# Attention's projections: all ahead of the attention in split words, or pair by pair inside it in whole fp32

**Profiler page.** The page is one execution under the profiler, slowest core; times in us unless marked ns, Lnnn a source line. Parts: engine busy times, 40 slices in busy tenths (PEclk is TensorE's granted clock), DMA queues, the critical chain, the costliest instruction groups (busy, mean ns, idle before and its releaser), DMA issues.

```text
span 669.8 us, 11613 instructions
## 1 busy us (share of the span) xinstructions
PE 477.1 (71%) x3088; PEld 355.6 (53%) x3089; DVE 343.1 (51%) x1022; ACT 207.3 (31%) x610; POOL 371.2 (55%) x324
## 2 busy tenths in 40 slices
PE   3988887495758483813037698989999999999502
PEld 3986555262526252401013386778777877787302
DVE  6857897473557553620011364555555555555216
ACT  3535652050314140100000054444543444444200
POOL 6630102727272737477710057888888888888800
PEclk9997995675577656766569899999999999999755
DMA  6258130352035315533447147888788888884055
GB/s 203 77 193 284 26 120 15 86 191 84 22 87 191 84 36 151 177 90 90 130 138 181 52 72 131 141 139 144 139 142 141 138 142 143 140 142 98 2 177 214
DMA packets 64792, 82.94 MB, mean 124 GB/s; under 512 B 14272, under 2 KB 53824, under 8 KB 64756
## 3 DMA queue, kind: packets, MB, share of 16 engines
q1 hardware_dynamic: 37556, 54.51, 26.7%
q0 software_dynamic: 27200, 27.98, 24.3%
HBM read 42.67 MB, written 43.93 MB: 129 GB/s over the span
## 4 chain that ended last, share of the span: by engine, by line
issue 25%; PE 23%; DVE 15%; another core or an unknown queue 14%; DMA 11%; POOL 7%; ACT 3%; POOLq 1%; SPq 1%; DVEq 0%; ACTq 0%
DMA sums<-ysb,tin 8%; POOL sums L382 6%; PE ps L800 3%; PE ps L875 3%; DMA fin<-sums 3%; PE ps L975 2%; PE ps L854 2%; PE ps L908 2%; PE ps L965 2%; DVE prob L588 2%; PE ps L918 2%; DVE rden L614 1%; PE ps L849 1%; PE ps L1039 1%
## 5 line engine op out<-in xcount | busy, mean ns | idle before, releaser
L382 POOL DMA_INDIRECT sums<-ysb,tin x132 | 204.9, 1552 | 95.0 <-ACT ysb L501 58.0
L362 POOL DMA_INDIRECT slots<-xr,dest x128 | 127.3, 995 | 55.9 <-issue 36.8
L1039 PE MATMUL ps<-w_all,hts 128*128 x528 | 136.7, 381 | 8.3 <-DVE act_t L759 4.5
L1039 PEld LDWEIGHTS ps<-w_all,hts 128*128 128x128 f32 x528 | 99.1, 190 | 25.7 <-issue 12.5
L750 DVE COPY hts<-ps 128x256 f32<-128x256 f32 x132 | 55.9, 424 | 70.8 <-PE ps L1030 54.4
L1053 PE MATMUL ps<-w_all,ats 128*128 x264 | 84.5, 403 | 0.0
L501 ACT ACTIVATE ysb<-ps 128x256 f32<-128x256 f32 x132 | 50.6, 384 | 108.9 <-DMA sums<-ysb,tin 103.0
L357 POOL TENSOR_TENSOR rstd<-ve,cst 100x1 f32<-100x1 f32 x16 | 9.1, 572 | 95.8 <-DVE ve L605 95.8
L759 DVE SCALAR_TENSOR_TENSOR act_t<-opened_t,tin,ps 128x128 f32<-128x128 f32 x132 | 45.9, 348 | 21.0 <-DVE opened_t L754 13.4
L875 PE MATMUL ps<-cst,prob 100*100 100x100 f32 x256 | 40.0, 303 | 23.3 <-issue 12.9
L1030 PE MATMUL ps<-cst,tin 128*128 128x128 f32 x264 | 50.8, 275 | 2.5 <-issue 1.9
(11 more groups left out here) (155 smaller groups left out, 684.3 us busy)
## 6 DMA issues: line engine op xcount, KB each, us to landing
tin<-slots SPq DMA_DIRECT2D x132, 144.5 KB
w_all<-w_exp SPq DMA_DIRECT2D x3, 2304.0 KB, 8.5
fin<-sums SPq DMA_DIRECT2D x12, 400.0 KB
slots<-pad SPq DMA_DIRECT2D x33, 144.5 KB, 2.2
sums<-pad SPq DMA_DIRECT2D x2, 1664.0 KB, 8.6
w_all<-w_exp SPq DMA_DIRECT2D x1, 2688.0 KB, 12.4
sums<-ysb,tin POOLq DMA_INDIRECT x132
slots<-xr,dest POOLq DMA_INDIRECT x128
```

The source lines that it names most:

```text
L362: pool.indirect_dma_start(slots[:], bass.IndirectOffsetOnAxis(ap=dest[:, B % XR, r:r + 1], axis=0), xr[:, B % XR, :], None).then_inc(rows_ ...
L382: pool.indirect_dma_start(sums[j % NSUM][:], bass.IndirectOffsetOnAxis(ap=tin[:, j % RING, ID:ID + 1].bitcast(U32), axis=0), ysb[:, j % YR ...
L1039: last = t.matmul(ps[:, 2 + s % 2, 0:2 * FI].rearrange("p (t n) -> p t n", t=2), hts[:, s % 2, k, :], w[:, k], start=(k == 0), stop=(k == ...
```

**Timings so far.**

| | us |
|---|---|
| median of 3 runs | 670.53 (664.83 to 672.86) |
| profiled execution | 671.59 |
| its span | 669.8 |
| PE busy | 477.1 (71%) |
| DVE busy | 343.1 (51%) |
| ACT busy | 207.3 (31%) |
| POOL busy | 371.2 (55%) |
| mean granted TensorE clock | 0.818 of full speed |

**Task.**

```python
x = x + xattn(layernorm(x), ctx, ctx, Wq, bq, Wk, bk, Wv, bv, Wo, bo)   # 16 heads of 16, causal
h = layernorm(x)
scores = sigmoid(h @ gate_w.T)                      # 32 experts
tki = top8 of (scores + gate_bias) within the best 4 of 8 groups
tkw = 2.5 * scores[tki] / sum(scores[tki])
routed = sum over the 8 of tkw * ((silu(h @ gate_e) * (h @ up_e)) @ down_e)
shared = (silu(h @ sg.T) * (h @ su.T)) @ sd.T
x = x + routed + shared
```

**Patch.** The block of projections ahead of the attention is gone. Pair 0 is projected first; the keys, queries and values of pair p+1 are projected inside the iterations of pair p, as plain fp32 matmuls, two batches wide, and held for one pair. ScalarE does the normalising and all evictions of the projections. The value bias is folded with the output bias into one row (`bias_row`). Of the 32 experts' weights 22 are loaded at the start and 10 after the attention. The routing of pair k comes in iteration 2k+5 (before: 2k+6), its destinations in 2k+6 (before: 2k+7), and the scatters of batch B-4 follow the scale of batch B (before: B-5). `xr` holds all 16 batches.

```diff
-XR = 8
+XR = NB
+XN = 12
+EARLY = 22
...
+            rows_load(2)
+            rows_load(3)
+            sp.dma_start(rb_o[:], row_bias[1:2, :].to_broadcast([S, D])).then_inc(bias_in, 16)
+            sp.dma_start(bv[:], row_bias[0].rearrange("(k p) -> p k", p=P), allow_slow_non_contiguous=True).then_inc(bias_v_in, 16)
+            sp.dma_start(wo[:], w_attn[:, 3, :, :]).then_inc(weight_in[3], 16)
+            for g in range(1, NG):
+                context_load(g)
...
+            for first in range(0, EARLY, EARLY // 2):
+                experts_load(first, first + EARLY // 2)
...
+            for g in range(NG):
                 sp.wait_ge(x1_ready, BG * (g + 1))
                 sp.dma_start(of_group(sums[0], g), x_all[:, g * BG:(g + 1) * BG, :]).then_inc(x1_out, 16)
+
+            sp.wait_ge(pv_psum, NB)
+            sp.wait_ge(score_psum, NB)
+            sp.wait_ge(v_psum, NP)
+            experts_load(EARLY, NE)
...
+            biased(0)
+            biased(1)
+            for B in range(NB):
+                scale_of(B)
+                if B in (0, 1):
+                    biased(2 + B)
+                if B >= 4:
+                    rows_to_experts(B - 4)
+            for B in range(NB - 4, NB):
...
+            def normalised(p):
+                a.wait_ge(nmr_ready, p // 2 + 1)
+                if p >= XN // 2:
+                    a.wait_ge(xt_psum, p - XN // 2 + 1)
+                for B in (2 * p, 2 * p + 1):
+                    a.activation(xn[:, B % XN, :], x_all[:, B, :], ACT.Identity, bias=nmr[:, B:B + 1],
+                                 scale=rstd[:, B:B + 1]).then_inc(xn_ready, 1)
+
+            def xt_out(p, bank):
+                a.wait_ge(xt_psum, p + 1)
+                a.activation(h_all[:, :, p * PB:(p + 1) * PB], ps[:, bank, 0:KC * PB].rearrange("p (k t) -> p k t", k=KC),
+                             ACT.Copy).then_inc(xt_ready, 1)
+
+            def keys_out(p, bank):
+
+                a.wait_ge(k_psum, p + 1)
+                if p:
+                    a.wait_ge(score_psum, 2 * p)
                 for m in range(KC):
...
+                    for t in range(2):
+                        a.activation(k_s[:, m, t, :], ps[:, bank, m * PB:(m + 1) * PB], ACT.Identity, bias=bias_k[:, t, m:m + 1],
+                                     scale=parity[:, t:t + 1]).then_inc(k_ready, 1)
+
+            def queries_out(p, bank):
+                a.wait_ge(q_psum, p + 1)
                 for m in range(KC):
...
+                    a.activation(q_s[:, m, :], ps[:, bank, m * PB:(m + 1) * PB], ACT.Identity,
+                                 bias=cb[:, 0, m:m + 1]).then_inc(q_ready, 1)
+
+            def values_out(p, bank):
+                a.wait_ge(v_psum, p + 1)
+                if p:
+                    a.wait_ge(pv_psum, 2 * p)
+                a.activation(v_s[:].rearrange("p b (n a d) -> p (b n) a d", a=4, d=DH)[:, :, 0::3, :],
+                             ps[0:S, bank, :].rearrange("p (n t d) -> p n t d", t=2, d=DH), ACT.Copy).then_inc(v_ready, 1)
...
+            normalised(0)
+            a.wait_ge(bias_k_ready, 2)
+            keys_out(0, 5)
+            xt_out(0, 4)
+            values_out(0, 7)
+            queries_out(0, 6)
+            normalised(1)
+            xt_out(1, 4)
+            normalised(2)
+            xt_out(2, 5)
...
             for i in range(NB):
+                p = i // 2
                 exps(i, 0)
                 exps(i, 1)
+                if i >= 2 and i % 2 == 0:
+                    values_out(p, 5)
                 if i >= 4:
                     a.wait_ge(pt_psum, RG * i + 1)
                     tanh_of_logits(i - 4, 4, TG)
@@ -454,12 +469,24 @@
                 exps(i, 2)
                 turned_out(i, 1)
                 exps(i, 3)
+                if i == 0:
+                    normalised(3)
+                    xt_out(3, 6)
+                    normalised(4)
+                    xt_out(4, 7)
                 turned_out(i, 2)
                 turned_out(i, 3)
+                if i < 3:
+                    normalised(5 + i)
                 if i >= 2:
                     second_norm(i - 2)
                 if i >= 3:
                     rows_turned(i - 3)
+                if i % 2 == 0 and p + 1 < NP:
+                    keys_out(p + 1, 4)
+                    queries_out(p + 1, 5)
+                if i in (1, 3, 5):
+                    xt_out(5 + i // 2, 4)
...
+            for g in range(1, NG):
+                group_stats(g)
+                shift_group(g)
+            v.memset(run[:], 0.0).then_inc(run_ready, 1)
...
             for i in range(NB):
                 maximum(i)
                 differences(i)
+                if i == 0:
+                    row_of_biases()
                 if i >= 2:
                     residual(i - 2)
+                if i >= 5 and i % 2 == 1:
+                    route((i - 5) // 2)
                 if i >= 6 and i % 2 == 0:
-                    route(i // 2 - 3)
+                    v.wait_ge(pt_ready, RG * i + 2)
+                    positions_read((i - 6) // 2, 5)
+                    destinations((i - 6) // 2)
                 if i >= 2:
                     shift(i - 2)
                 if i >= 1:
-                    v.wait_ge(pv_psum, i)
-                    if i >= 7 and i % 2 == 1:
-                        positions_read((i - 7) // 2)
                     outputs_scaled(i - 1)
-                if i >= 7 and i % 2 == 1:
-                    destinations((i - 7) // 2)
...
-            def product(out, pairs):
-
-                n = 3 * len(pairs)
-                i = 0
-                for w_h, w_l, m_h, m_l in pairs:
-                    for w, m in ((w_h, m_h), (w_h, m_l), (w_l, m_h)):
-                        last = t.matmul(out, w, m, start=(i == 0), stop=(i == n - 1))
-                        i += 1
-                return last
...
+            def keys(p, bank):
                 for m in range(KC):
...
+                    for k in range(KC):
+                        last = t.matmul(ps[:, bank, m * PB:(m + 1) * PB], wa[:, 1, k, m * P:(m + 1) * P], ctx[:, k, p * PB:(p + 1) * PB],
+                                        start=(k == 0), stop=(k == KC - 1), skip_group_check=True)
+                last.then_inc(k_psum, 1)
...
+            def values_projected(p, bank):
+                for j in range(2):
+                    for k in range(KC):
+                        last = t.matmul(ps[0:S, bank, j * D:(j + 1) * D], ctx[:, k, p * PB + j * S:p * PB + (j + 1) * S], wa[:, 2, k, :],
+                                        start=(k == 0), stop=(k == KC - 1), skip_group_check=True)
+                last.then_inc(v_psum, 1)
...
+            keys(0, 5)
+            t.wait_ge(weight_in[2], 16)
+            values_projected(0, 7)
+            turn_input(0, 4)
+            t.wait_ge(weight_in[0], 16)
+            t.wait_ge(xt_ready, 1)
+            queries(0, 6)
             t.wait_ge(const_cast, 2)
-            t.wait_ge(weight_in[3], 16)
-            t.wait_ge(gate_in, 32)
-            t.wait_ge(k_odd_ready, KC * NG)
-            t.wait_ge(v_ready, NB)
-            t.wait_ge(q_ready, KC * NG)
-            t.wait_ge(pads_ready, 4 + NG)
-            scores(0)
-            for i in range(NB):
-                turn(i, 0)
-                turn(i, 1)
+            t.wait_ge(pads_ready, 5)
+            scores(0, 0)
+            turn_input(1, 4)
+            turn_input(2, 5)
+            t.wait_ge(v_ready, 1)
+
+            def iteration(p, e):
+                i = 2 * p + e
+                turn(p, e, 0)
+                turn(p, e, 1)
                 if i + 1 < NB:
-                    scores(i + 1)
-                turn(i, 2)
-                turn(i, 3)
+                    scores(p + e, 1 - e)
+                if i == 0:
+                    turn_input(3, 6)
+                    turn_input(4, 7)
+                    t.wait_ge(xt_ready, 5)
+                    t.wait_ge(weight_in[3], 16)
+                    t.wait_ge(bias_v_in, 16)
+                    for k in range(KC):
+                        last = t.matmul(ps[0:S, 7, 0:D], bv[:, k:k + 1].to_broadcast([P, S]), wo[:, k, :], start=(k == 0),
+                                        stop=(k == KC - 1), skip_group_check=True)
+                    last.then_inc(bias_psum, 1)
+                turn(p, e, 2)
+                turn(p, e, 3)
                 if i:
                     project(i - 1)
                 if i >= 3:
                     turn_rows(i - 3)
-                values(i)
...
+                if p + 1 == NP:
+                    pass
+                elif e == 0:
+                    t.wait_ge(pt_ready, RG * i + 3)
+                    keys(p + 1, 4)
+                    t.wait_ge(pt_ready, RG * i + 4)
+                    queries(p + 1, 5)
+                else:
+                    if p < 3:
+                        t.wait_ge(pt_ready, RG * i + 3)
+                        turn_input(5 + p, 4)
+                    t.wait_ge(pt_ready, RG * i + 4)
```

(152 more changed lines are left out.)

174 lines of the change are left out of this document (53 added, 121 removed).

**Outcome.** New time over old: 1.0294, so slower.

The changed kernel takes 690.0 us (median of 10 runs, 688.16 to 693.4) against 670.2 us (664.83 to 674.07, 10 runs) for the kernel before: a ratio of 1.0294, 95% interval 1.0257 to 1.033. It is slower, above the range that was given, where a gain was forecast.

A forecast was written before the change was run, and what follows sets the result against it. The prediction took the time up to the expert loop, which waits for GpSimd's last scatter, as what the change acts on; -24 +6 -8 +7 +8 = -11 us gave 659 us, range 638 to 683.

The forecast's parts named there:

- Routing one batch sooner saves one, -8 us.: From first scores to first scatter eight batches pass in 65.4 us; routing one batch sooner saves one, -8 us.
- In the scatter stage four pairs are still projected; most falls where TensorE waits anyway: +2 us each, +8.: Scatter stage: projecting four late pairs costs +2 us each, +8 us, mostly hidden in TensorE's waits.
- The strongest way to the other side: TensorE at low clock pays 10 us in each of four late pairs, 2 us per early batch: +54, not +15; 698 us.
- Scores sooner, -24 us: Start: scores could begin about 30 us sooner without the projection block, but VectorE's statistics of four groups come first: -24 us.
- the first batch, +6: First batch of attention: it pays for transposes and the bias row, +6 us (estimate).
- the early batches, +7 (+1 each): Early batches, before the scatters: busy VectorE hides most of the projections' cost, leaving +1 us a batch, +7 us.
- The experts do not change.: Expert loop, which starts once all rows are scattered: no change in its time was forecast.

**Why the prediction was wrong.**

The forecast was 659 us, a gain of 11 us; the changed kernel takes 690.0 us, 20 us more than the one before. The main cause is the routing, which the change puts one batch sooner while it still stands, on VectorE, ahead of the scaling of the attention outputs. GpSimd's scatters come in bursts of 16, one for each pair of batches, and there the routing waits for the tanh of the gate that ScalarE delivers only 2 us after a burst; its own 4.8 us then delay all that follows. With the routing moved behind the scaling, and nothing else, the changed kernel takes 664.5 us, 0.9956 of the kernel before (0.9915 to 0.9997), where it had been 1.0294.

Each half of the change was also run alone. The table gives the ratio to the kernel before and the sum of the first four gaps (a gap is the time from the start of the last scatter of one burst to the first of the next):

| | projections ahead of the attention | projections between the batches, and the rest of the change |
|---|---|---|
| routing as before | 1; 53.2 us | 1.0127 (1.0085 to 1.0168); 67.2 us |
| routing one batch sooner | 1.0218 (1.0131 to 1.0306); 66.9 us | 1.0294 (1.0257 to 1.033); 81.8 us |

By the ratios the sooner routing costs some 11 to 15 of the 20 us, and the rest of the change some 5 to 9, where -3 us had been forecast for it (estimates from differences of the ratios; the intervals of the two kernels with the sooner routing overlap, so the 5 is not clear of the noise). In the first four gaps each of the two adds 14 to 15 us. So the routing is the larger part of the loss, but not all of it; the changed kernel comes down to 0.9956 because the sooner routing behind the outputs is better than the old order too: with the projections ahead it gives 0.9938.

In the profiled executions the time to the first addition into the sums, where the expert loop takes over, grew by 21.2 us (389.6 to 410.8):

| part | forecast | measured |
|---|---|---|
| first scatter | -19 | -12.7 |
| first four gaps (53.2 to 81.8 us) | +8 | +28.6 |
| fifth and sixth gap (8.2 and none, to 25.5 and 3.7 us) | 0 | +21.0 |
| last scatter to first addition (53.2 to 38.8 us) | 0 | -14.4 |
| rest, lengths of the bursts | 0 | -1.3 |

- *"Routing one batch sooner saves one, -8 us."* This is the step that failed. The saving is real: routing sooner alone brought the first scatter of the kernel before 6.8 us forward. But the forecast took it as free for all later batches. In the kernel before, the routing used a tanh one batch old and ran inside the burst, where attention stands nearly still; a batch sooner it needs the newest tanh, and the routing comes out of the burst into the gap. In the kernel before, that step alone made the second to fourth gap, 14.2, 13.7 and 11.6 us, into 18.5, 18.6 and 18.3 us, and the ratio 1.0218. The forecast had from the rows that attention and scatters take turns, but did not ask what VectorE did during the burst and what the moved routing would wait for.
- *"In the scatter stage four pairs are still projected; most falls where TensorE waits anyway: +2 us each, +8."* This term was too small: +8 us, against +14 to +15 us with the same order of the routing on both sides (53.2 to 67.2, and 66.9 to 81.8), and +20 us with the routing sooner and behind the outputs (44.0 to 64.1). What does not fall into waits is the part of the projections that stands in every gap: in the changed kernel the values' projection with 3.3 us, in the one with the routing as before the keys and queries with 3.0 us. What share ScalarE's evictions have was not separated.
- *The strongest way to the other side* had been named as TensorE paying for the projections in full at the low clock, 698 us. The measured 690.0 us came close to it, but not by that way: it held 40 us for the four late pairs, and the projections with all else but the routing added 14 to 15 us to the gaps. With the columns of the projections of pairs 2 to 7 cut to 8 the kernel took 693.3 us, no less; as the granted clock fell from 0.70 to 0.54 with it, that run does not price the projections.
- *Scores sooner, -24 us; the first batch, +6; one routing batch less, -8; the early batches, +7 (+1 each).* The sum was -19 us and came to -12.7, as each term but the second fell short by a little. VectorE's first maximum starts at 28.4 us instead of 49.6 (-21.3); the first batch takes 13.0 us instead of 7.6 (+5.4). From the second maximum to the first scatter it is 56.0 us in the kernel before, 66.6 with the rest of the change and the routing as before (+10.6, against +7), and 59.1 in the changed kernel (-7.5 for the routing). The timeline of the changed kernel shows two early waits, the second of them in the first batch:

```profile
18.20 0.36 DVE L574 TENSOR_SCALAR bias_k<-cb,parity 128x2 f32<-128x2 f32 x2 [9.65 <-DMA rb_o<-row_bias]
...
41.05 0.42 DVE L691 TENSOR_TENSOR bias_row<-ps,rb_o 100x256 f32<-100x256 f32 x1 [8.89 <-PE ps L976]
```

- *"The experts do not change."* The loop did not, but its neighbours did. Pair 5 has its positions computed after the loop, behind TensorE's first shared gate, as its timeline shows, so routing sooner does not help it:

```profile
301.74 4.60 PE L1024 MATMUL ps<-h_all,w_sh 128*128 128x400 f32 x8
...
306.47 0.21 PE L899 MATMUL ps<-mask_m,upper_b 100*100 100x64 bf16 x1
...
307.68 0.17 DVE L684 TENSOR_SCALAR dest<-best_d 100x16 uint32<-100x16 f32 x1
...
308.19 1.04 POOL L351 DMA_INDIRECT slots<-xr,dest  x1 [10.91 <-DVE dest L684]
```

  The gap between pair 4 and pair 5 is 25.5 us. In all kernels with the sooner routing the fifth gap is long (18.0 to 25.5 us), in the two with the later routing it is short (8.2 and 5.9 us). In return TensorE has begun five of the eight gate and up groups of the shared experts before the last scatter, where it was four, and the time from the last scatter to the first addition is 14.4 us shorter.
- What is the move of the projections worth, then? With the routing sooner and behind the outputs, the kernel with projections between the batches measured 0.9956 (0.9915 to 0.9997) and the one with projections ahead of the attention 0.9938 (0.9894 to 0.9981): no difference clear of the noise. The first scatter of the one with projections between is 11.7 us sooner (96.4 against 108.1 us), and its first four gaps give that back (64.1 against 44.0 us). With the routing as before, the move and the rest of the change cost 1.27%.

What stays open is why ScalarE and VectorE stand still in a burst. In the changed kernel ScalarE's wait ended 1.8 to 2.1 us after the last scatter of each of the first five bursts, while in the second of them TensorE had finished the transposes it was waiting for some 8 us before; the trace names no releaser ("remote"). The end of the burst alone cannot be what releases it: in the kernel before the wait ended 1.9 to 2.4 us after the first three bursts, but 3.9 and 5.2 us before the end of the next two, and in the one with the projections ahead and the routing sooner and behind the outputs it ended 1.1 to 5.5 us before the end of all five. A burst with smaller rows or fewer scatters was not run.

**What to carry to other kernels.**

Before a step is moved forward in an engine's order, look up in the trace which input it will then wait for, and what that engine did in the time the step comes from: work that sat in a dead stretch was free, and moved out of it is paid (here 4.8 us of routing, 4 to 5 us a gap). Put short chains with a late input behind what other engines wait for, not ahead of it. When a change has two halves, run each alone: here both cost. And when an experiment takes work off TensorE, look at the granted clock before reading a price from it: here it fell from 0.70 to 0.54 and the time did not move.

**What the runs showed of the hardware.**

- During a burst of GpSimd's indirect DMAs, 1.0 us each and 0.3 us apart, TensorE's matmuls come in groups with "issue" gaps of about 0.2 to 1.1 us, and ScalarE sits still once for 9 to 20 us in each of the first five bursts of seven profiles. VectorE's longest standstill in a burst is 4 to 17 us, the longest ones (16 to 17 us) where it waits for ScalarE's tanh. ScalarE's ends about 2 us after many of the bursts, but up to 9.5 us before the end of others.
- TensorE's clock: with the columns of six pairs' projections left out, the granted clock of the scatter stage fell from 0.70 to 0.54 and the same 32 value matmuls took 1.56 instead of 0.89 us. The Trainium skill, "TensorE: Matmul & The Clock Gate", section "What's actually happening", says the gate is set "based on how busy the PE has been recently", with 1.2 and 2.4 GHz as its two levels; this case agrees as far as it goes, less work and a lower clock, while the busy time in the profile stayed the same (29.09 and 29.56 us of 40).
- VectorE and GpSimd: one tiny VectorE operation on 100x1 elements, 0.15 us elsewhere, took 2.31 us while GpSimd added the bias row to a group of four batches. The timeline of the changed kernel:

```profile
64.64 2.36 POOL L330 TENSOR_TENSOR x_all<-x_all,bias_row 100x1024 f32<-100x1024 f32 x1
64.71 2.31 DVE L616 SCALAR_TENSOR_TENSOR nmr<-mv,rstd 100x1 f32<-100x1 f32 x1 [0.67 <-POOL rstd L346]
```

  The Trainium skill, "Trainium Architecture — The Big Picture", section "What this means for kernel authors", says the port pair shared by the two engines is "an exclusive lock (not a bandwidth split)"; the trace agrees, the small operation ends with the large one. The same happened at 55.09 us. By VectorE's maxima the two batches with these collisions take 9.6 us each and their neighbours 8.0, so they cost about 3 us (an estimate from these four times), which no term of the forecast held.
